# Scatter rows read once per batch, and copied on chip into the second buffer

## The edit

SyncE loads only the first of the two stage buffers. POOL waits for that load, copies the 2 x 128 elements per partition into the second buffer, and waits for the copy together with the three tag copies before it scatters. The wait counts follow.

```diff
             def load_stage(n):
-                for s in range(TOPK):
-                    sp.dma_start(stage[:, s, :, 0:E], xn_dram[:, bass.ds(n * TT, TT), :]).then_inc(staged, 16)
+                sp.dma_start(stage[:, 0, :, 0:E], xn_dram[:, bass.ds(n * TT, TT), :]).then_inc(staged, 16)
...
                     nc.gpsimd.tensor_copy(stage_pos[:], pos_all[:, bass.ds(b * TT, TT), :]).then_inc(tagged, 1)
-                    pool.wait_ge(staged, b * 32 + 32)
-                    pool.wait_ge(tagged, b * 3 + 3)
+                    pool.wait_ge(staged, b * 16 + 16)
+                    nc.gpsimd.tensor_copy(stage[:, 1, :, 0:E], stage[:, 0, :, 0:E]).then_inc(tagged, 1)
+                    pool.wait_ge(tagged, b * 4 + 4)
                     pool.sem_inc(stage_ready, 1)
                     for s in range(TOPK):
                         for t in range(TT):
```

## What the kernel has to compute

```python
xn = _layernorm(x, axis=-1)
s = _L0_attn_ref(xn, ...)          # 16 heads, causal, relative keys and values
g = _silu(_L0_ffn_ref(xn, ...))
x = x + s * g
...
probs = jax.nn.softmax(xt @ gate_w + gate_b, axis=-1)
_, idx = jax.lax.top_k(probs, TOP_K)                      # TOP_K = 2
one_hot = jax.nn.one_hot(idx, NUM_EXPERTS, dtype=xt.dtype)
mask = (one_hot.sum(axis=1) > 0).astype(xt.dtype)
h1 = jax.nn.relu(jnp.einsum('th,ehf->etf', xt, w1) + b1[:, None, :])
out_e = jnp.einsum('etf,efh->eth', h1, w2) + b2[:, None, :]
out = jnp.einsum('eth,te->th', out_e, mask)
```

## Where the time went without the edit

| | us |
|---|---|
| median of three runs | 993.73 |
| lowest to highest | 991.23 to 994.89 |
| the profiled execution | 998.57 |
| its span | 996.8 |
| PE busy | 821.5 (82%) |
| DVE busy | 660.9 (66%) |
| ACT busy | 501.5 (50%) |
| POOL busy | 554.5 (56%) |

### Profiler output for the unedited kernel

How to read it: one execution, slowest core, us unless ns; L and a number is a source line. 1 busy time by engine, 2 the same in 40 slices (tenths; PEclk the granted TensorE clock), 3 DMA queues, 4 the chain that set the end, 5 groups by cost and what they waited for, 6 DMA issues and landing times. The chain is left out here.

```text
span 996.8 us, 21235 instructions
## 1 busy us (share of the span) xinstructions
PE 821.5 (82%) x7612; PEld 662.4 (66%) x7612; DVE 660.9 (66%) x1404; ACT 501.5 (50%) x917; POOL 554.5 (56%) x834
## 2 busy tenths in 40 slices
PE   2761468999999999999899988787999999999920
PEld 2760346666767676666666756555999999999910
DVE  6448366788878787878786877653555555555538
ACT  1120336777777777777777767462333333333322
POOL 0600426777777777677776776561555555555520
PEclk9999979999999999999999999997999999999965
DMA  9940275676766667676767667747422222222159
GB/s 225 179 98 0 59 133 135 142 167 152 168 156 155 165 150 171 140 172 143 170 141 171 139 153 164 174 133 210 139 70 75 73 67 75 72 69 74 51 222 301
DMA packets 190535, 135.90 MB, mean 136 GB/s; under 512 B 69976, under 2 KB 169720, under 8 KB 190432
## 3 DMA queue, kind: packets, MB, share of 16 engines
q1 hardware_dynamic: 127200, 86.63, 34.9%
q10 hardware_dynamic: 52480, 25.89, 11.6%
q0 software_dynamic: 10752, 22.03, 8.1%
HBM read 81.06 MB, written 52.24 MB: 134 GB/s over the span
## 5 line engine op out<-in xcount | busy, mean ns | idle before, releaser
L976 DVE TENSOR_REDUCE far_top<-ps_max 128x4 f32<-128x1024 f32 (+1 forms) x192 | 234.5, 1221 | 87.7 <-PE ps_max L1139 79.1
L813 ACT ACTIVATE probs<-ps_exp 128x1024 f32<-128x1024 f32 x192 | 196.7, 1025 | 150.4 <-PE ps_exp L1159 121.2
L1371 POOL DMA_INDIRECT outputs_dram<-y_sb,slots x142 | 148.7, 1047 | 133.7 <-DVE y_sb L1466 108.6
L785 POOL DMA_INDIRECT slots_dram<-stage,stage_pos x128 | 125.8, 983 | 61.2 <-issue 54.1
L1407 PEld LDWEIGHTS ps_y<-w_cur,hT 128*128 128x128 f32 x1136 | 137.8, 192 | 3.6
L1407 PE MATMUL ps_y<-w_cur,hT 128*128 128x128 f32 x1136 | 138.1, 275 | 0.0
L1395 PE MATMUL ps_h<-xT,w_cur 128*128 128x256 f32 x568 | 135.7, 382 | 0.0
L1395 PEld LDWEIGHTS ps_h<-xT,w_cur 128*128 128x128 f32 x568 | 103.3, 192 | 11.8 <-ACT xT L1422 0.4
L1429 ACT ACTIVATE hT<-ps_h,w_cur 128x256 f32<-128x256 f32 x142 | 59.6, 471 | 97.9 <-PE ps_h L1395 97.9
L1159 PE MATMUL ps_exp<-q_st,k_st 116*128 116x256 bf16 x512 | 80.2, 280 | 29.3 <-DMA q_st<-max_T 28.6
L749 POOL TENSOR_TENSOR pv_near<-near_v,p_near 128x144 f32<-128x144 f32 x192 | 77.5, 436 | 40.6 <-ACT p_near L886 40.2
(11 more groups left out here) (156 smaller groups left out, 1448.3 us busy)
## 6 DMA issues: line engine op xcount, KB each, us to landing
parts_dram<-parts ACTq DMA_DIRECT2D x64, 384.0 KB, 6.6
q_st<-parts_dram SPq DMA_DIRECT2D x64, 192.0 KB, 3.8
k_st<-parts_dram SPq DMA_DIRECT2D x64, 192.0 KB, 6.8
slots<-slots_dram SPq DMA_DIRECT2D x71, 129.0 KB, 2.2
stage<-xn_dram SPq DMA_DIRECT2D x64, 128.0 KB, 2.5
q_st<-parts_dram SPq DMA_DIRECT2D x64, 96.0 KB, 6.2
k_st<-parts_dram SPq DMA_DIRECT2D x64, 96.0 KB, 6.3
xn_dram<-xn_chunk SPq DMA_DIRECT2D x16, 256.0 KB, 6.4
```

The costliest lines, as they stand in the source:

```text
L785: nc.gpsimd.indirect_dma_start(xd, bass.IndirectOffsetOnAxis(ap=stage_pos[:, t, s:s + 1], axis=0), stage[:, s, t, :], None).then_inc(scatt ...
L813: nc.scalar.activation(probs[s][:], ps_exp[:], ACT.Exp, scale=RS).then_inc(exp_done, 1)
L976: nc.vector.tensor_reduce(far_top[:, t, w * g:w * g + w], ps_max[:].rearrange("p (h k) -> p h k", h=w), AX.X, ALU.max).then_inc(max_rd, 1)
L1371: nc.gpsimd.indirect_dma_start(yd, bass.IndirectOffsetOnAxis(ap=slots[u][:, t, E:].bitcast(U32), axis=0), y_sb[u][:, t, :], None).then_inc ...
```

## Timing with the edit

Run time went up by 1.6%.

The kernel took 1011.94 us (median of 4 runs, 1005.28 to 1020.92), the kernel before 993.55 us beside it (4 runs, 991.23 to 994.89). The ratio is 1.0165, with a 95% interval of 1.0099 to 1.0232: slower, by some 10 to 23 us. The ratio leaves out the run of 1020.92 us, which counts as slow because it lies over 1.5% above the fastest of the four. The span of the profiled execution is 1007.0 us, against 996.8 us.

The account below looks back on a forecast made before the run. It took the attention stage to be bound by the scatter's end, which sets when SyncE asks for the stacks. Copy +0.6, issue -0.45 and traffic -0.4 gave about -0.2 us per batch, about -6 us over some 30: 988 us, range 976 to 1001.

Parts of the forecast that it names:

- the pauses of PE: Attention stage: PE's pauses come from DMA, waiting for row maxima (13.0 us in fifteen batches) and stacks (PE 3.3 us).
- This term of the sum: POOL, each batch: the added 256-element copy takes 0.4 to 0.7 us and delays scatter and SyncE's wait, counted +0.6 us.
- 0.45 us for the issue: SyncE's queue, each batch: with one stage load fewer, SyncE issues 0.45 us less, counted -0.45 us.
- 0.4 us for the traffic: DMA ahead of the stacks, each batch: 128 KB less is 0.8 us of traffic, half counted, -0.4 us.
- Its way to the slower side: POOL, pad-row batches: 0.6 us delay reaches ACT's remainders, stacks start 0.3 us later times 30, about 1002 us; chance 0.25.

## Looking back

### Why the prediction was wrong

The main cause of the loss is a collision between POOL and DVE. The copy makes POOL 0.4 us later in turns that also scatter a pad row. There, DVE's first near product, which reads two tensors from SBUF, then starts about 1.0 us after POOL's near products and is kept out, as a rule until POOL pauses: 3.4 us instead of 0.48 us. Products of about 3 us or more came 7 times in the trace after the change and 2 times in the one before. PE then waits up to 1.9 us for DVE, and in five of seven cases its clock fell to the 1.2 GHz level for some microseconds afterwards (for one of the five the trace before has a like fall without a long product). When the product took its second operand from PSUM (the attention scores are then wrong, the work is the same) and everything else of the change stayed, the kernel ran in 988.7 us, against 989.5 us for the old kernel with the same edit. The changed kernel without the edit took 1011.94 us.

The Trainium skill's page "SBUF — State Buffer", section "Who interferes with whom", says that a DVE instruction with two SBUF inputs contends with a GpSimd instruction that reads SBUF, and that one with at most one SBUF input, outside DVE's 2-port perf modes, does not. The traces agree: up to 3.47 us with two SBUF inputs, at most 0.479 us for the same product with one of them in PSUM.

Point by point:

- The prediction read the pauses of PE as waits for DMA, for row maxima and stacks. They are there (26.6 and 11.4 us between 150 and 680 us of the trace before), but what grew was another, PE waiting for DVE's maxima: 3.7 us before, 13.4 us after in that stretch.
- It sized the copy at 0.4 to 0.7 us, likely 0.6. The copy took 0.39 us, and the scatter starts 1.32 us after the start of the last tag copy instead of 0.98 us, so 0.34 us later. This term of the sum, +0.6 us a batch, was too high. With the first product on one SBUF operand in both kernels, the change as a whole cost nothing that can be told (988.7 and 989.5 us), so the copy's own delay never reached the time.
- It credited the removed read with 0.45 us for the issue and 0.4 us for the traffic in every batch. The issue did shrink (0.39 us instead of 0.90 us). But with the read taken out and no copy the kernel took 993.97 us against 994.1 us, where 0.85 us a batch would have been some 26 us over 30 batches. SyncE's saved time went into its own waits for ACT, PE and the scatter (22 us longer in all between 150 and 680 us), and PE waited as long as before. This step failed: the credit should have been about zero, and at most 4 us in all.
- It set a forecast of 988 us on the sum of these terms, -0.2 us a batch (they add up to -0.25). This step failed too. The sum had no term for DVE: it put at nothing, without a reason, what a later POOL does to DVE's instructions. There one instruction grows sevenfold when POOL's run moves by 0.4 us. That the changed kernel ran in 988.7 us once its product read one operand from PSUM doesn't bear the forecast out, since the old kernel with the same edit ran in 989.5 us.
- Its way to the slower side named the right turns, those with a pad row, where POOL hardly idles. But it expected the delay to reach the stacks by way of ACT, 0.3 us a turn and 1002 us in all. ACT's wait for POOL's remainder did appear (7 times) and came to only 1.6 us between 350 and 600 us. With the collision taken away, the same late POOL cost nothing, so this mechanism is not the one that slowed the kernel, and 1002 us was 10 us too low and nearer to the measured time than 988 us by luck.
- The signs stood in the trace before. In it DVE's two near products had a mean of 619 ns between 150 and 680 us, over a minimum of 469 ns, and a maximum of 3468 ns. A group whose mean is far above its minimum should have been looked at.

What stays open is why the product gets through at all in some turns. In four traces it reads SBUF twice: before, after, with the read alone removed, and with the copy alone added. Where POOL made no pause in these, it was let in between POOL's near products when it came 1.08 us or more behind their start, and kept out at 1.05 us or less. No run shows what decides this, nor why two products of nearly 3 us got in shortly before POOL's pause. Each traced execution is a single one, and with the copy alone it had 3 long products, not 7, so their number varies or differs between these kernels; the runs don't show which. Nor is it settled whether the removed read saves something when the copy is there: the copy alone measured 1.0266, with the read gone 1.0165, but these two were not run side by side, and single runs of both spread from about 1005 to 1021 us.

### What to carry to other kernels

Before work goes to GpSimd, look at what VectorE does with two SBUF operands while GpSimd has no pause, and compare the minimum, the mean and the maximum of those instructions. An average hides how full an engine is where it counts: GpSimd was idle 44% of the kernel before, but only 30% between 150 and 680 us, and hardly at all in turns with a pad row. A copy of 0.39 us there made a product of 0.48 us last 3.4 us. In this case an operand read from PSUM took the instruction out of the collision. A read that leaves the queue is worth something only if the wait that ends last gets shorter.

### What the runs showed of the hardware that was not expected

- DVE's product was kept out not for one POOL instruction but for a run of them. In the turn shown it began during the near products and finished 0.29 us after the last of eight, 3.43 us in all, and five more turns of that trace were like it (3.41 to 3.45 us). In one turn it was through after 2.97 us, before the eighth POOL instruction ended, which took 0.92 us instead of 0.72 us.
- Where the product did get in among POOL's six near products, these took 2.56 us instead of 2.38 us. So letting it in cost POOL 0.18 us, while keeping it out cost DVE about 3 us.
- After a PE pause of 1.9 us the granted clock was 0.57 on average over the 4 us that began 1.6 us after the pause, and the same four matmuls took 1.04 us instead of 0.60 us. At (1 - 0.57) x 4 us this adds about 1.7 us, estimated from that window, to the pause.
